# A transformer block on one core: two orders in the last stage, and silu formed from tanh

**Profile.** The page is one execution under the profiler, slowest core; times in us unless marked ns, Lnnn a source line. Parts: engine busy times, 40 slices in busy tenths (PEclk is TensorE's granted clock), DMA queues, the critical chain, the costliest instruction groups (busy, mean ns, idle before and its releaser), DMA issues. The chain is left out here.

```text
span 1398.2 us, 20189 instructions
## 1 busy us (share of the span) xinstructions
PE 1293.9 (93%) x7964; PEld 522.3 (37%) x7964; DVE 467.1 (33%) x1309; ACT 1122.3 (80%) x1305; POOL 88.0 (6%) x110
## 2 busy tenths in 40 slices
PE   7789999999999999999999999999976789888987
PEld 4322223333333333333333333333334455555554
DVE  4402003213232321422223232132235555565555
ACT  4569999999999999999999999999952244444442
POOL 0000000001000001000000000010000111101101
PEclk9989999999999999999999999999988899999999
DMA  6515203112310402131141031130011122332330
GB/s 208 151 32 170 61 27 100 52 35 72 106 36 27 125 27 62 50 103 35 39 134 41 27 113 40 35 120 29 9 61 60 69 103 109 128 135 83 128 128 23
DMA packets 45314, 108.25 MB, mean 77 GB/s; under 512 B 7456, under 2 KB 26784, under 8 KB 42144
## 3 DMA queue, kind: packets, MB, share of 16 engines
q1 hardware_dynamic: 44064, 102.72, 22.8%
q10 hardware_dynamic: 1152, 4.19, 0.9%
HBM read 73.08 MB, written 33.82 MB: 76 GB/s over the span
## 5 line engine op out<-in xcount | busy, mean ns | idle before, releaser
L884 ACT ACTIVATE p_sb<-psum 128x1024 f32<-128x1024 f32 x1024 | 940.9, 1086 | 17.3 <-PE psum L794 17.3
L810 PE MATMUL psum<-p_sb,v_w 128*32 128x512 f32 x4096 | 547.5, 607 | 0.7 <-ACT p_sb L884 0.7
L794 PE MATMUL psum<-q_sb,k_sb 32*128 32x512 f32 x2048 | 373.3, 496 | 11.3 <-ACT p_sb L884 11.3
L794 PEld LDWEIGHTS psum<-q_sb,k_sb 32*128 32x128 f32 x2048 | 159.8, 182 | 390.7 <-ACT p_sb L884 351.5
L1044 PE MATMUL psum<-act_h,e 128*128 128x512 f32 x256 | 137.4, 621 | 40.9 <-DVE act_h L1124 40.9
L1100 ACT ACTIVATE act_h<-psum 128x512 f32<-128x512 f32 x128 | 76.5, 598 | 115.8 <-PE psum L1022 114.2
L914 DVE COPY o_sb<-psum 128x512 f32<-128x512 f32 x64 | 44.3, 692 | 363.5 <-PE psum L810 363.5
L1022 PE MATMUL psum<-xh,w_hi 128*128 128x512 f32 x192 | 136.7, 712 | 7.9 <-POOL xl L998 7.9
L810 PEld LDWEIGHTS psum<-p_sb,v_w 128*32 128x32 f32 x4096 | 80.7, 108 | 127.5 <-issue 123.4
L917 DVE RECIPROCAL r_sb<-psum 128x16 f32<-128x16 f32 x64 | 16.5, 257 | 223.2 <-PE psum L818 223.2
L1092 ACT ACTIVATE sig<-psum 128x512 f32<-128x512 f32 x32 | 19.1, 597 | 88.5 <-PE psum L1022 88.5
(11 more groups left out here) (102 smaller groups left out, 805.2 us busy)
## 6 DMA issues: line engine op xcount, KB each, us to landing
q_sb<-q_rows SPq DMA_DIRECT2D x32, 512.0 KB, 3.8
parts<-comb_rows SPq DMA_DIRECT2D x8, 2048.0 KB, 7.0
q_rows<-parts SPq DMA_DIRECT2D x24, 512.0 KB, 5.0
k_rows<-parts SPq DMA_DIRECT2D x24, 512.0 KB, 5.2
k_sb<-k_rows SPq DMA_DIRECT2D x128, 96.0 KB
q_sb<-comb_rows SPq DMA_DIRECT2D x8, 1024.0 KB, 4.8
k_sb<-comb_rows SPq DMA_DIRECT2D x8, 1024.0 KB, 6.9
x_sb<-in_xT ACTq DMA_DIRECT2D x8, 512.0 KB, 5.1
```

The costliest lines, as they stand in the source:

```text
L794: mm = pe.matmul(psum[:, 2 * slot(p) + hh], k_sb[rows, u, t * P:(t + 1) * P].bitcast(F32R), q_sb[rows, u, c * NC:(c + 1) * NC].bitcast(F32 ...
L810: mm = pe.matmul(psum[32 * j:32 * j + 32, 6 + o % 2], v_w[:, u, t, j, :], p_sb[:, s % EXP_SLOTS, j, :], start=(t == 0), stop=(t == NT - 1))
L884: act.activation(p_sb[:, s % EXP_SLOTS, 2 * pair:2 * pair + 2, :], psum[:, 2 * slot(p):2 * slot(p) + 2, :], ACT.Exp).then_inc(exps, 1)
```

**Old kernel.**

| what | value |
|---|---|
| time, median of 3 runs | 1400.68 us (1400.3 to 1402.46) |
| profiled execution: its time, its span | 1399.85 us, 1398.2 us |
| TensorE matmuls busy | 1293.9 us, 93% |
| VectorE, ScalarE, GpSimd busy | 467.1, 1122.3, 88.0 us |
| TensorE busy in one steady chunk, 1253.26 to 1273.46 | 17.91 of 20.20 us, granted clock 1.00 |
| VectorE, ScalarE, GpSimd busy in that chunk | 11.39, 9.06, 2.23 us |
| silu (L1145), gated (L1151), scaling (L1124), mean of one | 0.684, 0.691, 0.687 us |
| sigmoid (L1092), gelu (L1100), mean of one | 0.597, 0.598 us |
| a table load of ScalarE in this stage | 1.283 us, 28 of them at L1092 and L1100 from 1070 us on |
| second chunk: gates end on VectorE, first scaling of the carried two starts | 1071.2, 1073.02 us |

**Reference program.**

```
x = layernorm(x + attention(x) @ w_proj + b_proj)
s = sigmoid(x @ router_w.T)                    # the two best of s + bias, their s normalised: comb
shared = (silu(x @ sw1) * (x @ sw3)) @ sw2     # hidden size 256
h      = gelu(x @ ew1[e])                      # e = 0..7, hidden size 128, erf gelu
routed = sum over e of comb[:, e] * (h @ ew2[e])
out = layernorm(x + shared + routed)
```

**Patch.** The GpSimd loop does both powers ahead of the low part of the next chunk. VectorE scales the last two experts of the chunk before (e = 6 and 7) ahead of silu and gated, not behind the first pair of them; the residual add stays where it was. Silu was z times sigmoid(z); now ScalarE gives t = tanh(z/2), VectorE forms (t + 1) * z, and gated multiplies that by 0.5 and the other product.

```diff
@@ gpsimd @@
                 for n in range(CHUNKS):
                     if n < CH:
                         add_bias(pool, n, 16 * B)
-                    if n + 1 < CHUNKS:
-                        split_lo(n + 1)
-                    if n < CH:
                         power(pool, EARLY + n, 0)
                     if n:
                         power(pool, n - 1, 1)
+                    if n + 1 < CHUNKS:
+                        split_lo(n + 1)
                 power(pool, CHUNKS - 1, 1)
@@ scalar @@
-                        act.activation(sig[:, s % 2], psum[:, H_BANKS[2 * s % 4]], ACT.Sigmoid).then_inc(sig_h, 1)
+                        act.activation(sig[:, s % 2], psum[:, H_BANKS[2 * s % 4]], ACT.Tanh,
+                                       scale=0.5).then_inc(sig_h, 1)
@@ vector @@
                     m = EARLY + u
+                    if u:
+                        for e in range(UPS - LAG, E):
+                            scale(u - 1, e)
                     for s in range(SB):
                         dve.wait_ge(sig_h, SB * u + s + 1)
-                        dve.tensor_tensor(silu[:, s % 2], psum[:, H_BANKS[2 * s % 4]], sig[:, s % 2],
-                                          ALU.mult).then_inc(silu_out, 1)
+                        dve.scalar_tensor_tensor(out=silu[:, s % 2], in0=sig[:, s % 2], scalar=1.0,
+                                                 in1=psum[:, H_BANKS[2 * s % 4]],
+                                                 op0=ALU.add, op1=ALU.mult).then_inc(silu_out, 1)
...
-                        dve.tensor_tensor(gated[:, s], psum[:, H_BANKS[(2 * s + 1) % 4]], silu[:, s % 2],
-                                          ALU.mult).then_inc(gated_out, 1)
+                        dve.scalar_tensor_tensor(out=gated[:, s], in0=silu[:, s % 2], scalar=0.5,
+                                                 in1=psum[:, H_BANKS[(2 * s + 1) % 4]],
+                                                 op0=ALU.mult, op1=ALU.mult).then_inc(gated_out, 1)
                         if u < CH and s == 0:
                             take_attn(dve, m, 0)
                         if u and s == 0:
-                            for e in range(UPS - LAG, E):
-                                scale(u - 1, e)
                             add_x1(u - 1)
```

**Estimate beforehand.** TensorE was taken to set the last stage's pace, busy 17.91 of 20.20 us per steady chunk. Steady waits 29.8, first-norm waits 10.3 and gate waits 3.4 summed to 43.5 us saved: 1357 us, range 1352 to 1365.

**Effect.** The changed kernel takes 1346.53 us (median; 1346.26 to 1346.90) beside 1400.49 us (1399.93 to 1402.46) for the one before. The profiled execution of the changed kernel took 1346.46 us, its span is 1344.8 us.

A forecast was written before the change was run, and what follows sets the result against it.

The forecast's parts named there:

- Two waits per steady chunk, one from each order: Last stage, steady chunks: TensorE waits 0.85 us through GpSimd's split before the power, 1.44 us through VectorE's late scalings; both go.
- The price of a wait, 0.85 and 1.44 us, 29.8 us in 13 chunks: Steady chunks of the last stage: removing both TensorE waits saves 2.29 us per chunk, 29.8 us in 13 chunks.
- The first norm's waits in the first two chunks, 10.3 us: First two chunks: GpSimd's order delays the first norm and its transposes; TensorE waits of 5.6 and 4.7 us should vanish.
- 3.4 us off the waits behind the router's gates: Two long TensorE waits, 5.6 us each: gate arithmetic remains, but work leaving from before the scalings saves 2.0 and 1.4 us.
- this clock effect: First chunks: fewer stalls may keep TensorE's clock up, a microsecond or two more, outside the sum.
- Tanh is worth about nothing: ScalarE: two table loads of 1.28 us per chunk go, but lie in time it would wait for TensorE; about no gain.
- The products of VectorE last the same: VectorE's products for silu and gated should still last 0.69 us.
- Less clock for a TensorE without pauses, 1412 us: Last stage: clock 0.83 instead of 1.00 stretches 17.9 to 21.6 us in 15 chunks, about 1412 us; slower given 0.015.

**Why the prediction had the right mechanism and too small a gain.**

The kernel went from 1400.49 to 1346.53 us, where 1357 us and a range of 1352 to 1365 us were forecast. The main cause is that TensorE, which sets the pace of the last stage, no longer waits twice per chunk for VectorE's scaled activations: a steady chunk (each of the 13 from the third on but the last, counted from one residual add to the next) went from 20.20 to 17.37 us, and 13 of them give 36.8 of the 53.4 us of span.

- **Two waits per steady chunk, one from each order: right.** The forecast put one wait down to GpSimd, which makes the low part of x ahead of the power, and the other to VectorE, which scales the last two experts behind silu and gated. With GpSimd's order put back alone the chunk was 18.49 us and the kernel 1378.41 us; with VectorE's order put back alone, 19.08 us and 1372.29 us. The two costs, 1.12 and 1.71 us, add up to the whole 2.83 us. In the kernel before, the norm stood 3.69 us for the power, and the two carried scalings started at 1270.00, though the last gelu had ended at 1265.71:

```profile
1263.91 1.36 DVE L1132 TENSOR_SCALAR o_t<-psum,mean,rstd 128x128 f32<-128x128 f32 x4 [3.69 <-POOL rstd L635]
1265.19 1.28 DVE L1124 TENSOR_TENSOR act_h<-act_h,k_sb 128x512 f32<-128x512 f32 x2
1269.40 0.69 DVE L1151 TENSOR_TENSOR gated<-psum,silu 128x512 f32<-128x512 f32 x1 [0.29 <-PE psum L1022]
1270.00 1.28 DVE L1124 TENSOR_TENSOR act_h<-act_h,k_sb 128x512 f32<-128x512 f32 x2
```

```profile
1265.11 0.60 ACT L1100 ACTIVATE act_h<-psum 128x512 f32<-128x512 f32 x1 [0.96 <-PE psum L1022]
```

- **The price of a wait, 0.85 and 1.44 us, 29.8 us in 13 chunks: mis-sized, and the main miss.** The forecast took the printed idle time for the cost. Each stall costs 0.27 us more, and it lies in TensorE's busy time, where idle time doesn't show it. Busy time of the same 61 matmuls was 17.91 us with two stalls, 17.64 with one (with either order put back), 17.37 with none. The distance of starts shows the two parts; where a matmul ends is modelled by the profile, so the line between idle and busy is its own, and the sum of 1.12 or 1.71 us is not. Without a stall a matmul of 0.40 us is followed by the next after 0.23 us; before a stall it runs out its 0.40, and 0.17 us of overlap is lost. And the next matmul starts 0.56 us after the pair behind a stall, in place of 0.46; why this pair takes 0.10 us longer is not shown. That makes 0.27 x 26 stalls = 7.0 us, so the term is 36.8, not 29.8 us. The Trainium skill, page "TensorE: Matmul & The Clock Gate", section "Step-by-step: what each phase is for", says that the draining of one matmul overlaps the filling of the next when they are issued back to back; the trace agrees, with starts 0.23 us apart for durations of 0.40 us.
- **The first norm's waits in the first two chunks, 10.3 us, and 3.4 us off the waits behind the router's gates: the waits went as forecast, the cost was again too small.** These two chunks became 16.5 us shorter, where 13.7 were forecast. The waits of 5.6 and 4.7 us vanished, and those behind the gates fell from 5.65 and 5.48 to 3.73 and 4.17 us, 3.2 together: 13.5 us of idle time. The other 3.0 us are busy time of the same matmuls, 51.63 us before and 48.65 after. Besides the drain and fill, each norm wait had been followed by matmuls at the lower level of the clock, 1.2 GHz: the first up product behind it took 1.41 us in place of 0.79, and the granted clock over the first chunk was 0.77, and 0.83 after the change. TensorE before and after:

```profile
1056.78 1.11 PE L531 MATMUL psum<-ident,u 128*128 128x128 f32 x4 [5.61 <-DVE u L578]
1058.61 1.41 PE L1022 MATMUL psum<-xh,w_hi 128*128 128x512 f32 x1
```

```profile
1050.88 0.60 PE L531 MATMUL psum<-ident,u 128*128 128x128 f32 x4
1051.77 0.79 PE L1021 MATMUL psum<-xh,w_hi 128*128 128x512 f32 x1
```

The forecast named this clock effect, but gave it a microsecond or two outside the sum. Putting GpSimd's order back alone made the two chunks 16.6 us longer, VectorE's alone 3.1 us. So nearly all of this part is GpSimd's, and the two don't add up: with GpSimd's order as it was, VectorE's made the two chunks no shorter (73.10 against 73.04 us): 3.2 us less idle time stand against 3.3 us more busy time at a lower granted clock. Why the lower level lasted longer there stays open.
- **Tanh is worth about nothing: right.** Tanh alone on the kernel before gave 1400.32 us (ratio 0.9997, interval 0.9986 to 1.0007), and the two orders with silu from the sigmoid gave 1347.82 us, with a steady chunk of 17.36 us. The reason given, that both table loads lie in time in which ScalarE would wait for TensorE, holds for the kernel before. With the pauses gone it holds for the second load, behind which the gelu still waited 0.36 us; the first outlasts ScalarE's wait of 0.96 us and delays the sigmoid by some 0.35 us, and no matmul waits for it.
- **The products of VectorE last the same: right**, 0.682 us for silu and 0.686 for gated, against 0.684 and 0.691.
- **Less clock for a TensorE without pauses, 1412 us: it didn't happen.** The granted clock of a steady chunk is 1.00 before and after.

Put together: 43.5 us forecast, 7.0 for the extra 0.27 us of each stall in the steady chunks, 2.8 in the first two, together 53.3 us of the 53.4. The price of the steady waits was the larger miss; with it right, the sum would have been 50.5 us and the time about 1350 us, still below the range; the rest of the miss is the clock with the drain and fill in the first two chunks, which no run here takes apart.

**What to carry to other kernels.**

Where matmuls are pipelined and one engine sets the pace, price a stall by the distance of starts with it minus that without it, not by the idle time printed beside it; here 0.85 was 1.12 and 1.44 was 1.71. Look next at what stands in front of the awaited instruction in the program order of a half-idle engine: VectorE was busy 11.4 of 20.2 us, and still the places of a few instructions on it and on GpSimd cost 53 us. A saved table load, or any saved work, is worth only what the pace-setting engine waits for.

**What the runs showed of the hardware that was not expected.**

Instructions of GpSimd and VectorE that overlap last longer. With the power first, the low part of x (128x512) runs while VectorE scales, and takes 1.59 us in place of 1.27 in a steady chunk; the power itself takes 1.39 in place of 1.00 us. Timelines of GpSimd and VectorE after the change:

```profile
1138.36 1.59 POOL L998 TENSOR_TENSOR xl<-qk_all,xh 128x512 fp32r<-128x512 f32 x1 [1.82 <-ACT xh L1083]
```

```profile
1138.12 0.68 DVE L1124 TENSOR_TENSOR act_h<-act_h,parts 128x512 f32<-128x512 f32 x1
1139.35 1.15 DVE L1124 TENSOR_TENSOR act_h<-act_h,parts 128x512 f32<-128x512 f32 x1 [0.54 <-ACT act_h L1100]
1140.90 0.69 DVE L1124 TENSOR_TENSOR act_h<-act_h,parts 128x512 f32<-128x512 f32 x1 [0.41 <-ACT act_h L1100]
```

The scaling that starts while the low part runs takes 1.15 us, the next one, after it, 0.69. The scaling that was already running when the low part started keeps its 0.68 us, so here the later of the two is the longer one. It isn't so each time: a scaling that starts in the last 0.31 us of the power, at 1136.23, takes 0.69 us. With GpSimd's order put back the two don't meet, and the low part is at 1.27 us again and the power at 1.00. It costs nothing here, since TensorE is full. The Trainium skill, page "GPSIMD Engine Reference", section "1. Specifications", says that the two share their SBUF interfaces, with contention when VectorE has two inputs there; the trace agrees, as the scaling has two, act_h and the router's weights.

A change of ScalarE's table took 1.31 us from the end of the gelu (1161.22) to the start of the sigmoid (1162.53) in the kernel with both orders and the sigmoid, nearly all of it the load of 1.28 us. Between the erf gelu and tanh no load stands: with tanh alone on the kernel before, the 27 loads of the 13 steady chunks fell to one.
